# Scores and units for two steps between products with V, in a gated cross-attention and expert layer

**Trace summary.** The page is one execution under the profiler, slowest core; times in us unless marked ns, Lnnn a source line. Parts: engine busy times, 40 slices in busy tenths (PEclk is TensorE's granted clock), DMA queues, the critical chain, the costliest instruction groups (busy, mean ns, idle before and its releaser), DMA issues.

```text
span 293.1 us, 5331 instructions; the slowest of 8 cores (291.2 to 293.1 us)
## 1 busy us (share of the span) xinstructions
PE 276.9 (94%) x2015; PEld 183.8 (63%) x2015; DVE 211.0 (72%) x474; ACT 185.7 (63%) x366; POOL 118.2 (40%) x128
## 2 busy tenths in 40 slices
PE   8969989999999999999999998999799789999993
PEld 2465856556666666665666665566355479888872
DVE  6369988897797888788879888878210174746995
ACT  1345317666666765775865665677588848988880
POOL 5286940745801751661490392140150160001551
PEclk9999999999999999999999999999989989999998
DMA  4276859203004203301500600200220000054001
GB/s 122 49 153 130 197 108 178 73 0 110 2 0 143 65 2 103 104 0 28 181 2 1 202 4 0 83 0 2 63 64 29 0 2 1 2 118 171 3 0 36
DMA packets 8692, 18.55 MB, mean 63 GB/s; under 512 B 1743, under 2 KB 4528, under 8 KB 8666
## 3 DMA queue, kind: packets, MB, share of 16 engines
q1 hardware_dynamic: 8666, 18.21, 24.2%
HBM read 11.07 MB, written 2.18 MB: 45 GB/s over the span
## 4 chain that ended last, share of the span: by engine, by line
PE 83%; DVE 7%; ACT 3%; DMA 2%; issue 2%; SPq 1%; POOL 0%; DVEq 0%; ACTq 0%; POOLq 0%
PE ps_a L529 19%; PE ps_y L564 16%; PE ps_s L492 14%; PE ps_m L492 3%; PE ps_m L727 3%; PE ps_a L660 3%; PE ps_a L661 2%; PE ps_a L664 2%; DVE kx L1093 2%; PE ps_a L537 2%; PE ps_a L534 2%; PE ps_s L693 2%; DMA kx<-k_parts 2%; PE ps_s L690 1%; PE ps_s L691 1%
## 5 line engine op out<-in xcount | busy, mean ns | idle before, releaser
L1021 DVE TENSOR_REDUCE max_x<-ps_a 128x1 f32<-128x400 f32 (+1 forms) x256 | 128.8, 567 | 17.3 <-PE ps_a L529 16.7
L856 ACT ACTIVATE probs<-ps_s 128x512 f32<-128x512 f32 x180 | 96.3, 605 | 59.5 <-PE ps_s L492 59.4
L529 PE MATMUL ps_a<-kx,q 128*128 128x400 f32 (+1 forms) x256 | 94.3, 379 | 3.4 <-DMA kx<-k_parts 2.2
L492 PE MATMUL ps_s<-q,kx 128*128 128x512 f32 x180 | 72.3, 410 | 0.9 <-DMA q<-shift_t 0.9
L529 PEld LDWEIGHTS ps_a<-kx,q 128*128 128x128 f32 x256 | 47.9, 188 | 25.8 <-DVE max_x L1021 13.4
L1327 POOL TENSOR_SCALAR q<-q_rows,head_mask 128x512 fp32r<-128x512 f32 (+1 forms) x32 | 46.9, 1483 | 36.3 <-DMA q_rows<-q_parts 36.3
L564 PE MATMUL ps_y<-probs,v 128*9 128x256 f32 (+1 forms) x832 | 55.4, 380 | 1.5 <-POOL probs L1338 1.5
L1338 POOL TENSOR_SCALAR_AFFINE_SELECT probs<-probs 128x512 f32<-128x512 f32 x16 | 10.2, 637 | 75.3 <-ACT probs L856 75.2
L492 PEld LDWEIGHTS ps_s<-q,kx 128*128 128x128 f32 x180 | 33.7, 191 | 10.4 <-ACT probs L856 3.9
L564 PEld LDWEIGHTS ps_y<-probs,v 128*9 128x9 f32 (+1 forms) x832 | 17.2, 89 | 23.9 <-issue 5.3
L856 ACT ACTIVATE probs<-ps_m 128x512 f32<-128x512 f32 x44 | 27.4, 622 | 1.0 <-PE ps_m L492 1.0
(11 more groups left out here) (177 smaller groups left out, 375.6 us busy)
## 6 DMA issues: line engine op xcount, KB each, us to landing
ctx_in<-in_ffn_w SPq DMA_DIRECT2D x8, 512.0 KB, 4.1
kx<-k_rows SPq DMA_DIRECT2D x12, 232.1 KB, 3.2
kx<-k_parts SPq DMA_DIRECT2D x9, 232.1 KB, 4.7
k_rows<-probs SPq DMA_DIRECT2D x3, 512.0 KB, 7.3
q_rows<-q_parts SPq DMA_DIRECT2D x21, 64.0 KB, 2.5
q<-gate_rows SPq DMA_DIRECT2D x2, 512.0 KB, 6.6
probs<-gate_rows SPq DMA_DIRECT2D x2, 512.0 KB, 8.5
ctx_in<-in_ctx_t SPq DMA_DIRECT2D x2, 406.5 KB
```

What stands on the lines that cost most here:

```text
L492: pe.matmul(out, chunk, rows, start=True, stop=True).then_inc(scores_ready, 1)
L529: mm = pe.matmul(out[:, 0:width], q_n[:, i, CROSS, qt * P:(qt + 1) * P], kx[:, g, k0:k0 + width], start=True, stop=True)
L856: act.activation(out, score_banks[score_bank(number)].rearrange("p (i n) -> p i n", n=width), ACT.Exp, scale=SCALE).then_inc(exp_done, 1)
L1021: nc.vector.tensor_reduce(out, src, AX_X, ALU.max).then_inc(unit_reduced, 1)
```

**Starting point.**

| | before |
|---|---|
| measured time, median of 3 runs | 295.05 us (294.85 to 295.14) |
| the profiled execution's own time | 294.83 us |
| span of its slowest core (all cores) | 293.1 us (291.2 to 293.1) |
| PE busy | 276.9 us, 94% |
| VectorE (DVE) busy | 211.0 us, 72% |
| ScalarE (ACT) busy | 185.7 us, 63% |
| GpSimd (POOL) busy | 118.2 us, 40% |
| reduces of the units (L1021, `max_x`) | 256 of 567 ns |
| exponentials (L856, from `ps_s`) | 180 of 605 ns |
| matmuls of PV (L564) | 832, 55.4 us busy |

**Computes.**

```python
def attention(x, cross_input, ...):            # x: 256 rows of 128, cross_input: 1601 rows of 64
    scale = 1 / sqrt(8)                        # 16 heads of 8
    att = einsum('bhqd,bhkd->bhqk', q, k) * scale        # causal, 256 x 256
    y = einsum('bhqk,bhkd->bhqd', softmax(att), v)
    attc = einsum('bhqd,bhkd->bhqk', qc, kc) * scale     # 256 x 1601
    y = y + einsum('bhqk,bhkd->bhqd', softmax(attc), vc)
    return y.reshape(...) @ Wp + bp

x = x + tanh(g_xattn) * attention(layernorm(x), ctx_512, ...)
x = x + tanh(g_ffn) * ffn(layernorm(x), ...)   # router of 512 hidden, 8 experts of 512 hidden, top 2
```

**Patch.** A pass of the main loop is now a phase of two steps. A phase has eight slots; each slot issues its share of the units and one score matmul (of steps 2p + 1 and 2p + 2), and behind the eight slots come `pv(2p)` and `pv(2p + 1)`. The exponentials go to three buffers in turn: the two of `probs`, and the first part of `k_parts`, which is free once the key parts have been moved. `LEAD` is now 2 phases where it was 3 steps. The jobs of a group (turn of y, shift, heads, projection, rows) are placed in slots.

```diff
-LEAD = 3
+LEAD = 2
...
-    WIDE_FROM = SCORES_UNTIL[ALL - 10]
+    WIDE_FROM = SCORES_UNTIL[ALL - 11]
...
-    UNITS_AHEAD = [5, 3, 4, 5, 4, 5, 5, 5]
-    assert len(UNITS_AHEAD) == STEPS and sum(UNITS_AHEAD) == NU
+    UNITS_AHEAD = [11, 8, 9, 8]
+    assert len(UNITS_AHEAD) == PER_GROUP and sum(UNITS_AHEAD) == NU
     QSLOTS = 3
-
-    def ahead(s):
-
-        n, pos = divmod(s + LEAD, STEPS)
+    SLOTS = 2 * GROUP
+    TURN_AT, SHIFT_AT = 4, 2
+
+    def ahead(p):
+
+        n, pos = divmod(p + LEAD, PER_GROUP)
         if n == 0:
-            first, last = (EARLY + (NU - EARLY) * t // (STEPS - LEAD) for t in (s, s + 1))
+            first, last = (EARLY + (NU - EARLY) * t // (PER_GROUP - LEAD) for t in (p, p + 1))
...
+    def slot(units, j):
+        return units[len(units) * j // SLOTS:len(units) * (j + 1) // SLOTS]
...
+        probs_of = [probs[:, 0, :, :], probs[:, 1, :, :], k_flat[:, 0:GROUP * PAIR * T].rearrange("p (i n) -> p i n", i=GROUP)]
+
+        def probs_at(step):
+            return probs_of[step if step < 2 else (step - 2) % 3]
...
-            for s in range(ALL):
-                n, units = ahead(s)
-                done, d = divmod(s, STEPS)
-                for k in range(GROUP):
-                    if n < NG:
-                        for u in units[k:k + 1]:
-                            unit(n, u)
-                    if k == GROUP - 1 and d == 1 and done > 0:
+            for p in range(PHASES):
+                n, units = ahead(p)
+                done, at = divmod(p, PER_GROUP)
+                for j in range(SLOTS):
+                    for u in slot(units, j):
+                        unit(n, u)
+                    if at == 0 and j == TURN_AT and done > 0:
                         turn_y(done - 1)
-                    if s + 1 < ALL:
-                        scores(s + 1, k)
...
-                if s in ROUTER_STEPS:
-                    up(0, ROUTER_STEPS.index(s))
-                pv(s)
+                    if at == 2 and j == SHIFT_AT and done + 1 < NG:
+                        shift_job(done + 1)
...
+                    if p == 0 and j == GROUP:
+                        pv(0)
+                    scores(2 * p + 1 + j // GROUP, j % GROUP)
+                if p in ROUTER_PHASES:
+                    up(0, ROUTER_PHASES.index(p))
+                if p > 0:
+                    pv(2 * p)
+                pv(2 * p + 1)
...
-                if k == 0 and s >= 2:
+                if k == 0 and s in (2, 3):
                     act.wait_ge(pv_done, s - 1)
+                elif k == 0 and s == 4:
+                    act.wait_ge(first_own_in, 3 * DMA)
+                    for g in range(GROUPS):
+                        act.wait_ge(kx_in[g], 3 * DMA)
+                elif k == 0 and s > 4:
+                    act.wait_ge(pv_done, s - 2)
```

More of the change, by code:

```diff
@@ L64, in layer @@
     ALL = NG * STEPS
+    PHASES, PER_GROUP = ALL // 2, STEPS // 2
+    assert STEPS % 2 == 0
     QUARTERS = 4
@@ L95, in score_bank @@
             return k
-        small = divmod(s - 1, STEPS) in ((GROUPS, 2), (GROUPS, 3), (GROUPS + 1, 3), (GROUPS + 1, 4))
+        small = divmod((s - 1) // 2, PER_GROUP) in ((GROUPS, 1), (GROUPS + 1, 1))
         return 0 if small else SMALL_BANK
@@ L123, in layer @@
     HEAD_UNITS = 2 * QUARTERS
-    UNITS_AHEAD = [5, 3, 4, 5, 4, 5, 5, 5]
-    assert len(UNITS_AHEAD) == STEPS and sum(UNITS_AHEAD) == NU
+    UNITS_AHEAD = [11, 8, 9, 8]
+    assert len(UNITS_AHEAD) == PER_GROUP and sum(UNITS_AHEAD) == NU
     QSLOTS = 3
-    def ahead(s):
-        n, pos = divmod(s + LEAD, STEPS)
+    SLOTS = 2 * GROUP
+    TURN_AT, SHIFT_AT = 4, 2
+    def ahead(p):
+        n, pos = divmod(p + LEAD, PER_GROUP)
         if n == 0:
-            first, last = (EARLY + (NU - EARLY) * t // (STEPS - LEAD) for t in (s, s + 1))
+            first, last = (EARLY + (NU - EARLY) * t // (PER_GROUP - LEAD) for t in (p, p + 1))
         else:
             first, last = sum(UNITS_AHEAD[:pos]), sum(UNITS_AHEAD[:pos + 1])
-        return n + 1, list(range(first, last))
+        return n + 1, list(range(first, last)) if n + 1 < NG else []
+    def slot(units, j):
+        return units[len(units) * j // SLOTS:len(units) * (j + 1) // SLOTS]
     def turns_in_ring(n):
@@ L144, in layer @@
     RING = [("unit", 0, u) for u in range(NU)] + [("shift", 0, 0)] + [("unit", 1, u) for u in range(EARLY)]
[L145 to L154, removed]
+    for phase in range(PHASES):
+        group, at = divmod(phase, PER_GROUP)
+        n, units = ahead(phase)
+        for j in range(SLOTS):
+            RING += [("unit", n, u) for u in slot(units, j)]
+            if at == 0 and j == TURN_AT and group > 0 and turns_in_ring(group - 1):
+                RING.append(("turn", group - 1, 0))
+            if at == 2 and j == SHIFT_AT and group + 1 < NG and shift_in_ring(group + 1):
+                RING.append(("shift", group + 1, 0))
     RING_PLACE = {entry: k for k, entry in enumerate(RING)}
@@ L341, in layer @@
         CV_AT = list(range(18, 30))
-        ROUTER_STEPS = [ALL - 5, ALL - 4]
+        ROUTER_PHASES = [PHASES - 3, PHASES - 2]
         block = ctx.enter_context(nc.Block())
@@ L560, in pv @@
                     for i in range(GROUP):
-                        p_i, v_i, y_i = probs[:, s % 2, i, :], v[b][:, t, GROUP * g + i, :], ps_y[32 * i:32 * i + VW, :, :]
+                        p_i, v_i, y_i = probs_at(s)[:, i, :], v[b][:, t, GROUP * g + i, :], ps_y[32 * i:32 * i + VW, :, :]
                         if t < NCH:
@@ L776, in _ @@
                 unit(1, EARLY - GROUP + k)
-            for s in range(ALL):
-                n, units = ahead(s)
-                done, d = divmod(s, STEPS)
-                for k in range(GROUP):
-                    if n < NG:
-                        for u in units[k:k + 1]:
-                            unit(n, u)
-                    if k == GROUP - 1 and d == 1 and done > 0:
-                        turn_y(done - 1)
-                    if s + 1 < ALL:
-                        scores(s + 1, k)
[L789 to L799, removed]
-                if s in ROUTER_STEPS:
-                    up(0, ROUTER_STEPS.index(s))
-                pv(s)
+            for p in range(PHASES):
+                n, units = ahead(p)
+                done, at = divmod(p, PER_GROUP)
+                for j in range(SLOTS):
+                    for u in slot(units, j):
+                        unit(n, u)
+                    if at == 0 and j == TURN_AT and done > 0:
+                        turn_y(done - 1)
+                    if at == 2 and j == SHIFT_AT and done + 1 < NG:
+                        shift_job(done + 1)
+                    if done == GROUPS and at == 1 and j == 1:
+                        turn_heads(0)
+                    if done == GROUPS and at == 1 and j == 6:
+                        project(0)
+                    if done == GROUPS + 1 and at == 1 and j == 2:
+                        turn_rows(0)
+                    if p == 0 and j == GROUP:
[6 more added lines that the diff above has]
+                pv(2 * p + 1)
             up(0, RING_H - 1)
@@ L852, in exp @@
                 if d < STEPS - 1:
-                    out, width = probs[:, s % 2, 2 * j:2 * j + 2, c * T:(c + 1) * T], T
+                    out, width = probs_at(s)[:, 2 * j:2 * j + 2, c * T:(c + 1) * T], T
                 else:
-                    out, width = probs[:, s % 2, :, 0:P], P
+                    out, width = probs_at(s)[:, :, 0:P], P
                 act.activation(out, score_banks[score_bank(number)].rearrange("p (i n) -> p i n", n=width), ACT.Exp,
@@ L968, in _ @@
                 exp(0, k)
-            for s in range(ALL):
-                done, d = divmod(s, STEPS)
-                if d == 0 and done > 0:
+            for p in range(PHASES):
+                done, at = divmod(p, PER_GROUP)
+                if at == 0 and done > 0:
                     copy_y(done - 1)
[L973 to L976, removed]
+                for j in range(SLOTS):
+                    exp(2 * p + 1 + j // GROUP, j % GROUP)
+                    if at == 2 and j == SHIFT_AT and done + 1 < NG:
                         shift_rows(done + 1)
[L978 to L981, removed]
+                    if done == GROUPS and at == 1 and j == GROUP - 1:
+                        copy_heads(0)
+                    if done == GROUPS + 1 and at == 1 and j == GROUP - 1:
+                        rows_hi(0)
+            act.wait_ge(pv_done, ALL - 2)
             silu(0, 0)
@@ L1221, in _ @@
             dve.wait_ge(gate_set, 1)
[L1222 to L1231, removed]
+            for p in range(PHASES):
+                done, at = divmod(p, PER_GROUP)
+                n, units = ahead(p)
+                for j in range(SLOTS):
+                    for u in slot(units, j):
+                        reduce_unit(n, u)
+                    if at == 0 and j == TURN_AT and done > 0:
+                        scale_y(done - 1)
                 if NU - 1 in units:
```

(10 more changed lines are left out.)

**Outcome.** New time over old: 1.0283, so slower.

The changed kernel took 303.04 us (median of 4 runs, 302.59 to 303.78) against 294.95 us before (294.12 to 295.14): a ratio of 1.0283, interval 1.0256 to 1.0311. It is 8.1 us slower. The direction was forecast; the time lies above the range (290.0 to 300.5 us). All times are of fast runs; two of the six runs of the kernel with the longer lead were slow (312.66 and 317.78 us, one die at a lower granted clock, down to 0.86) and are left out.

What follows compares the result with a forecast made beforehand. It took TensorE to decide the main loop's order, VectorE close behind and pacing full phases after the change; 295 + 4 (groups 1 to 5) + 4.5 (group 0) - 6 (end) = 297.5, shaded to 297.0 us, range 290.0 to 300.5.

Steps and rivals of the forecast that it cites:

- The direction: Whole kernel: slower by over 0.2%, chance 0.56; within 0.2%, 0.10; faster by over 0.2%, 0.34.
- Saved switches: Entries into and exits from PV in the main loop: merging 32 pairs could give 32 x 0.23 = 7 us.
- the lower bound of 290 us: The other side: units keep pace, saved switches stay and the tail gains too; 290 us, faster by over 0.2% at 0.34.
- VectorE starved by double products: Phases with units: VectorE idle 1.2 us per full phase, 4.2 us a group, about 4 us more over groups 1 to 5.
- Group 0 with its 27 units in two phases: Start of the run: 27 units in two phases, not five steps, about 4.5 us more.
- About 6 us back in the end: After 206 us: units ending a step earlier and ScalarE running through two PVs bring roughly 6 us back.
- the forecast's sum of 297.5: Whole kernel: 295 + 4 + 4.5 - 6 = 297.5 us, shaded to 297.
- The shift wait of group 7: Group 7: PE idle 0.90 us for the DMA and 0.71 for the mask, hidden as units end a step earlier.
- ScalarE runs through two products: Where no units remain: ScalarE, three exponentials in 1.57 us, runs through two PVs with three buffers; part of the 6 us.

**Why the forecast had the direction and missed the size.**

**The main cause.** VectorE paces the part of the kernel with units, by its reduces over three banks of `ps_a`, and the change makes it wait more often for TensorE. With each reduce cut to half its columns (567 to about 365 ns) the kernel before took 291.4 us and the changed one 292.0 us: of 8.1 us, 0.5 are left. In groups 1 to 5 the short reduce took 2.9 us off the kernel before (119.9 to 117.0 us) and 8.2 us off the changed one (126.0 to 117.7 us). The largest single cause that a run isolates is one that the diff hardly shows: a score matmul stands directly ahead of the products, where in five of eight steps of a group it was a unit before. This alone, put into the kernel before, cost 4.1 us (298.9 us). A chain of kernels, each with one part of the change more, leads from 294.9 to 303.0 us:

| step | time, us | adds |
|---|---|---|
| kernel before | 294.9 | |
| units one step further ahead | 296.2 | 1.3 |
| phases, slots of the jobs and the third buffer, products single, a unit last ahead of each | 298.3 | 2.1 |
| products doubled | 300.5 | 2.2 |
| a score, not a unit, last ahead of the products | 303.0 | 2.5 |

What a part adds depends on the others. The order of unit and score was worth 4.4 us with single products (302.7 and 298.3 us) and 2.5 us with double ones. The step from the third to the fourth line also changes how the units are spread over the phases, and that alone moved a kernel with double products by 0.5 us (303.0 and 303.5) and one with single products by 2.1 us (304.8 and 302.7). So its 2.2 us are not the doubling's alone. Two kernels that differ in nothing but the doubling, both with the even spread and a score ahead of the products, took 302.7 us (single) and 303.5 us (double).

While TensorE multiplies with V it issues no unit, and VectorE lives on what lies in the banks. With a score between the last unit and the product, the last unit starts 0.6 us ahead of the product and not 0.3, so VectorE has used up more of its work when the product starts; and where a unit waits for its bank, the score behind it waits too, while the kernel before did the score during that wait. Behind the same product of the kernel before VectorE was idle for 0.46 us, and with only the order changed for 0.69 us. How the 4.1 us divide between the two effects isn't shown.

**Saved switches: seen in the trace, not in the time.** The forecast put 0.23 us on each merged pair of products, 7 us in all; it stood behind the lower bound of 290 us, not in the sum. The double product does last 1.85 us, not 1.96, and one entry is saved. But groups 1 to 5, with twenty such pairs, took 126.0 us, 6.1 us more. With the short reduce in both kernels they took 117.7 us against 117.0. Where the saving went there isn't shown.

**VectorE starved by double products: the waits came, but they don't explain the loss.** The forecast had 1.2 us of idle per full phase and 4.2 us a group; the trace has 1.09, 1.44, 0.83 and 1.71 us in the four phases from 124 us on, 5.1 us. (Its figure for a group before, 22.9 us, was a mean with the unit-free group of 17.1 us in it; groups 1 to 5 took 24.0 us each, and 25.2 us after.) It named the doubling as the reason for 4 us more in groups 1 to 5, where 6.1 us came. But with one product moved to the middle of the phase, and all else kept, these groups took 126.8 us and the kernel 304.8 us, no less, and VectorE waited as long in them (23.5 us in all for 23.0). With the units spread evenly they took 125.1 us with single and with double products alike. Only with a unit directly ahead of the products did the kernel with double products need more there, by 1.1 us (123.8 and 122.7 us), and those two kernels differ in the spread as well. This step put the loss on the wrong feature: the order alone, in the kernel before, made these groups 3.0 us longer (119.9 to 122.8 us). That its 4 us came as near to the 6.1 us measured as they did is partly luck.

**Group 0 with its 27 units in two phases: near.** 4.5 us were forecast, the first copy of `ps_y` came 3.6 us later (74.6 for 71.0 us); the longer lead alone made 2.0 us of it.

**About 6 us back in the end: the step that failed most.** The forecast took 6 us off for what follows 206 us. By the copies of `ps_y`, groups 6 and 7 became 1.4 us shorter and the rest 0.5 us: 1.9 us back, not 6. That is 4.1 us of the 5.5 us by which the time lies above the forecast's sum of 297.5; groups 1 to 5 add 2.1 us to the miss, group 0 takes 0.9 off, and the small rest lies between spans and measured times. (Counted from the last shift, at 206.6 us before and 212.3 after, the changed kernel even needed 2.2 us more: 88.6 for 86.5.) The shift wait of group 7 did vanish, as forecast, and the granted clock of groups 6 and 7 rose from 0.96 to 1.00. Against that stands one step more behind the last unit, and group 7 itself grew from 17.1 to 18.5 us. What failed is the statement that ScalarE runs through two products because it has three buffers. The buffers are not its limit: the scores lie in four banks, which hold four exponentials, and then it waits. The timeline of the changed kernel there:

```profile
225.88 0.73 PE L503 MATMUL ps_s<-q,kx 128*128 128x512 f32 x2
...
227.13 0.19 PEld L503 LDWEIGHTS ps_s<-q,kx 128*128 128x128 f32 x1 [0.48 <-ACT probs L872]
...
230.25 1.04 PE L575 MATMUL ps_y<-probs,v 128*9 128x256 f32 x16
...
231.83 1.09 ACT L872 ACTIVATE k_parts<-ps_s 128x512 f32<-128x512 f32 x2 [1.32 <-PE ps_s L503]
```

TensorE waits for ScalarE in the phase (0.48 us), then ScalarE for TensorE across the products (1.32 us). In the kernel before, ScalarE was idle for 0.39 to 0.53 us a step there. Moving one product of each pair to the middle of the phase, and nothing else, brought group 7 from 18.5 to 16.4 us. All four kernels with double products have 18.5 us in it; of those with single products, the kernel before has 17.1 us, its copy with the short reduce 16.8 us, and the other five 16.2 to 16.4 us, with two buffers or with three. It is the same starvation that the forecast saw for VectorE and did not apply to ScalarE.

In "Perfetto Trace Analysis" (Optimization Strategy) the Trainium skill reads the same gap, repeated on the engine that should be saturated, as a possible sign that there isn't enough SBUF or PSUM for the next tile. The trace fits that: VectorE's gap of 0.8 to 1.7 us comes back at each double product, with three banks of 0.5 us each against 1.85 us. No run gave it a fourth bank.

What stays open: the 2.1 us between the kernel with the longer lead (296.2 us) and the one with phases, slots and the third buffer (298.3 us). The third buffer, its waits and the places of the turn of y and of the shift weren't tried one by one.

**What to carry to other kernels.**

Before a long block on the engine that feeds others, ask for each consumer how much work its banks hold when the block starts, and compare it with the block; do that for every consumer and for the stages in which another one sets the pace. What stands directly ahead of the block counts as much as its length: put there the instruction whose result the slowest consumer needs, and behind a wait nothing that could have gone ahead of it. Here that order was worth 2.5 to 4.4 us of 300, with no work added or removed. A shorter consumer, by the same edit in both kernels, shows in one pair of runs whether a loss is one of pace.

**What the runs showed of the hardware.**

A product with V costs TensorE more than its matmuls at its entry. From the start of a score to the start of a unit it is 0.23 us (124.58 to 124.81 us in the kernel before), from a score to a product 0.32 us (128.45 to 128.77 in the changed kernel), and the second product of a pair begins 0.87 us behind the first (128.77 to 129.64) where a single one takes 0.98 us. Each product loads 9 columns of weights and writes to one of four places, 32 partitions apart. In "TensorEngine Tiling (Array Packing)" (Key Properties) the Trainium skill says that changing the tiling mode drains TensorE. The trace agrees in sign, if an entry into a product is such a change, which no row says: about 0.1 us more ahead of a product, and 0.1 us less for the second of a pair. It was not expected that twenty such entries fewer in groups 1 to 5, with VectorE relieved by a short reduce, would bring nothing that can be measured (117.7 us for 117.0).
